# A seventh group of fc2 that is multiplied up in PSUM instead of being computed with three matmuls

## The chip, the cores and the metric

One core of a Trainium2 chip runs the whole program. The metric is the device time of one execution in microseconds (us), median of three runs. Everything is fp32 or fp32r (the same 32 bits as TensorE reads them); no half-precision type is used.

## The reference, cut to what matters

```python
# x: [16, 512, 512]; batch b is x[b]
def cond(x, W1, b1, v, types):                    # attention pooling over masked positions
    scores = tanh(x @ W1 + b1) @ v                # [16, 512]
    p = softmax(where(mask(types), scores[:, None, :], -1e30))
    return (p @ x) / mask.sum(-1)[..., None]      # "pooled", [16, 512, 512]

def ffn(h0):
    h = layernorm(h0) * gamma + beta
    w1 = (fc1_q - 128.0) * fc1_scales             # one scale per 128 rows of K and column
    y = silu(h @ w1 + fc1_bias)                   # [.., 2048]
    w2 = (fc2_q - 128.0) * fc2_scales             # [2048, 512], 16 groups of 128 rows
    return h0 + 0.5 * (y @ w2 + fc2_bias)

out = x + ffn(cond(x, ...))
```

The part that the change touches is `y @ w2`: a sum over 16 groups k of 128 rows, where group k has its own scale for every one of the 512 output columns.

## The kernel before

**Batches and slots.** The 16 batches run one after the other in function `ffn(b, ...)`, which every engine has in its own form. A batch is 32 slots, i = 0 to 31. In slot i TensorE does two fc1 steps (one quarter c of the contraction for two columns k of y, of the batch and, near its end, of the next one), then the preparation steps that stand in its plan for the slot, then two fc2 steps: group k = i // 2 for row blocks r = 0, 1 (even slot) or r = 2, 3 (odd slot). The sums of fc2 stay in four PSUM banks, `z_ps[0]` to `z_ps[3]`, for the whole batch.

**Exact and inexact groups.** A matmul in fp32r takes a value whose mantissa is short without loss. y is split into `y_hi` and `y_lo` (ScalarE line 570 rounds, VectorE line 967, `split_y`, subtracts). The codes minus 128 times a power of two are short as well. For the groups in the list `WHOLE` the weight is held in such a form: the mantissa of the column's scale is left out, w2_hi alone is exact, and a row block needs two matmuls (lines 1213 and 1216). After the group, VectorE multiplies the four banks by the quotient of this group's mantissas and those of the next group in `WHOLE` (line 976, `rescale_z`; the last quotient carries the factor 0.5). Each group in between is scaled relative to the next one in `WHOLE`, which isn't a power of two, so its weight is split as well and a row block needs three matmuls (line 1215 multiplies with `w2_lo`). Before the change `WHOLE` is 0, 3, 5, 9, 10, 11; so six groups have two matmuls and ten have three, and there are 24 operations of line 976 per batch.

**What waits for a rescale.** The rescale of group k is in VectorE's slots 2k + 1 (blocks 0 and 1) and 2k + 2 (blocks 2 and 3), ahead of the slot's preparation steps. TensorE's fc2 of group k + 1 waits for it block by block (line 1211). VectorE waits for the matmuls of the block (semaphores `z_part` and `fc2_done`).

**Preparation of the next batches.** `cond_steps` puts the attention pooling and layernorm of batch b + 1 and b + 2 into the slots, by the plans `PE_PLAN`, `ACT_PLAN` and `DVE_PLAN`. Those around the change, for batch b + 1: PZ0 to PZ3 on TensorE in slots 12 to 15 (line 1148 has the last matmul of each) are the pooled rows, four row blocks; ScalarE moves each out (line 631, slots 12 to 15). POOL adds it to x (line 492). VectorE has the splits of x XS2 and XS3 with the statistics LN0 and LN1 in slots 13 and 14, LN2 in slot 15 (line 903), and in slot 16 LN3, then RSTD (lines 907 to 918, a chain of short operations that each wait for the one before) and H (line 923, four normalisations). After H POOL adds the bias (line 500), SP's queue moves the rows to their transposed place (line 441), and VectorE turns them in slot 24. The low half of y for group k is VectorE's split in slot 15 for k = 8, in slot 17 for k = 9, in slot 19 for k = 10, first in the slot in each case. TensorE's fc2 of a group waits for it (line 1207), and ScalarE's silu of k + 2 waits for the split of k (line 652).

**Batch 0** is different: the plan for the batch after it is four slots later (`DELAY`), and `DVE_LATE` and `ACT_LATE` add the making of the weights in pieces: D2 computes fc2's weight of a unit of `UNITS2` (line 956), W2 rounds it on ScalarE (line 670), L2 subtracts for `w2_lo` (line 961), D1 makes fc1's (line 951). A unit in `WHOLE` has D2 alone. Batch 15 prepares nothing.

**Tables.** POOL computes in the prologue the units by which the weights are scaled (`SEGMENTS`, line 539: groups k0 to k1 relative to group k) and the quotients (line 542), and SP stores them in DRAM and loads them back spread over the partitions: the first three quotients into `z_ratio`, the rest into the buffer `e1[1]` once fc1's weights of the second quarter are made (line 433). In batch 0 the first operation of a rescale waits for its load (line 975).

Every engine runs its instructions in the order written. Waits are semaphores.

Of the kernel before, what the change touches and what calls it, by code (L numbers as in the profile page):

```python
# [18 lines left out]
def build(nc, x, itok, cond_w, cond_b, cond_v, gamma, beta, fc1_q, fc1_s, fc1_b, fc2_q, fc2_s, fc2_b, out):  # L19
# [3 lines left out]
    ND = D // P  # L23
    NF = F // P
    UNITS1 = ((0, 2), (2, 3), (3, 4), (4, 6), (6, 8), (8, 10), (10, 12), (12, 16))
    UNITS2 = ((0, 1), (1, 2), (2, 3), (3, 4), (4, 5), (5, 6), (6, 8), (8, 9), (9, 12), (12, 16))
    WHOLE = (0, 3, 5, 9, 10, 11)
    EARLY = 3
    SEGMENTS = ((1, 3, 3), (4, 5, 5), (6, 9, 9))
    NZ = NJ * len(WHOLE)  # L30
    NROWS = 2 * ND + NF + 2 + ND * NF
    NG = NF // ND
# [11 lines left out]
    with ExitStack() as ctx:  # L44
        def sb(name, shape, dt=F32):
            return ctx.enter_context(nc.sbuf_tensor(name, shape, dt))

        def sem(name):
            return ctx.enter_context(nc.semaphore(name))
# [83 lines left out]
        z_ratio = sb("z_ratio", [P, EARLY, D])  # L133
        z_ratios = [z_ratio[:, j, :] for j in range(EARLY)] + [e1[1][:, j, :] for j in range(len(WHOLE) - EARLY)]
        units_dram = nc.dram_tensor("units_dram", [NF + len(WHOLE), D], F32, kind="Internal").ap()
        QC = 2 * Q
        NC = D // QC
        s2_c, m2_c, i2_c = (h_rows[0:QC, 1 + n, 0:NF * NC].rearrange("p (k j) -> p k j", k=NF) for n in range(3))
        u2_c = h_rows[0:QC, 0, 0:(NF + len(WHOLE)) * NC].rearrange("p (k j) -> p k j", j=NC)

# [33 lines left out]
        def bank(name):  # L174
# [24 lines left out]
        w1_unit = {k0: sem(f"w1_unit{k0}") for k0, _ in UNITS1}  # L199
        w2_unit = {k0: sem(f"w2_unit{k0}") for k0, _ in UNITS2}  # L200
        xt_tr = sem("xt_tr")
# [83 lines left out]


        DVE_LATE = {0: [("L2", 1), ("D1", 4)], 1: [("D2", 2)], 2: [("D2", 3)], 3: [("L2", 2)], 4: [("D1", 6), ("D2", 4)],
                    5: [("D2", 5)], 6: [("L2", 4)], 7: [("D1", 8)], 8: [("D2", 6)], 10: [("L2", 6)], 11: [("D1", 10)], 12: [("D2", 8)],
                    14: [("L2", 8)], 15: [("D1", 12)], 16: [("D2", 9)], 19: [("D2", 12)], 22: [("L2", 12)]}
        ACT_LATE = {2: [("W2", 2)], 5: [("W2", 4)], 9: [("W2", 6)], 13: [("W2", 8)], 20: [("W2", 12)]}  # L290

# [23 lines left out]
        def z_count(b, k, r):  # L315

            return b * NZ + WHOLE.index(k) * NJ + r + 1

        def z_part_count(b, k, r):

            return b * (NZ - len(WHOLE)) + WHOLE.index(k) * (NJ - 1) + r + 1

# [29 lines left out]
        def w2_views(k0):  # L352

            part = slice(k0, dict(UNITS2)[k0])
            return tuple(t[:, part, :] for t in (q2, s2, w2_hi, w2_lo))
# [114 lines left out]
        def _(pool):  # L470
# [39 lines left out]
            def step(ins):  # L510
                steps[0] += 1
                ins.then_inc(tok_step, 1)
                pool.wait_ge(tok_step, steps[0])
# [23 lines left out]
            pool.wait_ge(masks2, 1)  # L537
            for k0, k1, k in SEGMENTS:
                step(g.tensor_tensor(u2_c[:, k0:k1, :], s2_c[:, k0:k1, :], i2_c[:, k:k + 1, :].to_broadcast([QC, k1 - k0, NC]), ALU.mult))
# [763 lines left out]
```

## Time and profile before

| | |
|---|---|
| median of 3 runs | 1328.56 us (1328.5 to 1328.77) |
| profiled execution, own time | 1328.0 us |
| its span | 1326.2 us |
| mean granted TensorE clock | 0.995 |
| matmul records of TensorE | 5859 |
| line 1215 (fc2 with w2_lo) | 640 matmuls, 390 ns each as shown |
| line 976 (rescale) | 384 operations, 690 ns (192) and 687 ns (192) |
| ScalarE's share of the span | 76% |
| POOL's share of the span | 15% |

The span is the time from the first to the last instruction, the execution's own time has 1.8 us around it. A matmul's shown duration overlaps with the next one's, so what one costs is read from the distance of starts. The first rescales of the table read `z_ratio`, the others `e1[1]`.

### The profile page before, as it was taken

Reading aid. Unit: us, or ns where it says so; the run is one execution under the profiler, and the core shown is the slowest. Engines: PE = TensorE matmul, PEld = TensorE weight load, DVE = VectorE, ACT = ScalarE, POOL = GpSimd, SP = SyncE. Lnnn points to the kernel's source line nnn. Section 1 sums busy time; section 2 is a strip of 40 time slices with the busy share of each in tenths; the row PEclk is TensorE's granted clock in tenths of the full one; section 3 lists DMA queues with packets and bytes.
Section 4 is the critical chain, followed back from the end, with each engine's and each line's share of the span. In section 5 each row is a group of like instructions: output and inputs, shape, how many; then the busy total and the mean of one; then the engine's idle time right before and its main releaser. Section 6 shows DMA issues by size and latency. Waiting matters only on the chain.

```text
span 1326.2 us, 20218 instructions
## 1 busy us (share of the span) xinstructions
PE 1291.6 (97%) x5859; PEld 992.7 (75%) x5859; DVE 1067.3 (80%) x2063; ACT 1009.1 (76%) x1661; POOL 200.0 (15%) x166
## 2 busy tenths in 40 slices
PE   7887999999999999999999999999999999999999
PEld 5565877777777777777777777777777777777787
DVE  6899788888788787888888788888888888888744
ACT  3676788877788787787877788877788877787875
POOL 3303011030300203011030301203021030301100
PEclk9998999999999999999999999999999999999999
DMA  8962103131140312313131130313213131230100
GB/s 237 221 214 32 65 9 56 65 64 65 27 102 3 64 65 47 84 16 64 49 64 66 33 96 1 65 65 54 75 17 78 36 64 64 37 91 1 32 32 32
DMA packets 274235, 84.54 MB, mean 64 GB/s; under 512 B 250026, under 2 KB 250692, under 8 KB 273604
## 3 DMA queue, kind: packets, MB, share of 16 engines
q1 hardware_dynamic: 272944, 82.96, 26.3%
q8 instruction: 64, 1.05, 0.3%
q14 instruction: 55, 0.45, 0.1%
q10 hardware_dynamic: 1172, 0.08, 0.1%
HBM read 51.47 MB, written 16.86 MB: 52 GB/s over the span
## 4 chain that ended last, share of the span: by engine, by line
PE 74%; DVE 12%; ACT 6%; issue 4%; SPq 2%; DMA 1%; ACTq 0%; DVEq 0%
PE y_ps L1184 14%; PE z_ps L1213 14%; PE y_ps L1185 13%; PE z_ps L1216 13%; PE z_ps L1215 8%; SPq L441 2%; DVE scratch L923 2%; ACT y_ps L659 2%; ACT L602 1%; PE a_ps L1143 1%; PE a_ps L1094 1%; PE a_ps L1148 1%; PE a_ps L1145 1%; PE a_ps L1144 1%; PE a_ps L1095 1%
## 5 line engine op out<-in xcount | busy, mean ns | idle before, releaser
L659 ACT ACTIVATE y_ps<-y_ps,ratio 128x512 f32<-128x512 f32 x768 | 474.1, 657 | 151.6 <-PE y_ps L1185 149.3
L1213 PE MATMUL z_ps<-w_hi,y_hi 128*128 128x512 f32 x1024 | 414.2, 405 | 11.4 <-DVE z_ps L976 7.3
L1184 PE MATMUL y_ps<-hT_hi,w 128*128 128x512 f32 x1016 | 409.3, 403 | 5.6 <-ACT y_ps L659 4.5
L1216 PE MATMUL z_ps<-w_hi,y_lo 128*128 128x512 f32 x1024 | 400.8, 391 | 0.0
L1185 PE MATMUL y_ps<-hT_lo,w 128*128 128x512 f32 x1016 | 397.6, 391 | 0.0
L967 DVE TENSOR_TENSOR y_lo<-y_f,y_hi 128x512 fp32r<-128x512 f32 x256 | 199.6, 780 | 149.2 <-ACT y_hi L570 148.1
L1213 PEld LDWEIGHTS z_ps<-w_hi,y_hi 128*128 128x128 f32 x1024 | 192.9, 188 | 84.5 <-issue 22.8
L1184 PEld LDWEIGHTS y_ps<-hT_hi,w 128*128 128x128 f32 x1016 | 191.1, 188 | 84.6 <-ACT y_ps L659 32.3
L1215 PE MATMUL z_ps<-w_lo,y_hi 128*128 128x512 f32 x640 | 249.8, 390 | 0.0
L653 ACT ACTIVATE y_f<-y_ps,vec_cols,mant 128x512 f32<-128x512 f32 x256 | 185.3, 775 | 77.3 <-PE y_ps L1185 73.2
L492 POOL TENSOR_TENSOR x<-x,scratch 128x512 f32<-128x512 f32 x64 | 91.7, 1435 | 946.6 <-ACT scratch L631 946.6
L1216 PEld LDWEIGHTS z_ps<-w_hi,y_lo 128*128 128x128 f32 x1024 | 193.1, 189 | 39.6 <-issue 0.2
L1185 PEld LDWEIGHTS y_ps<-hT_lo,w 128*128 128x128 f32 x1016 | 191.6, 189 | 34.3
L570 ACT ACTIVATE y_hi<-y_f 128x512 fp32r<-128x512 f32 x256 | 160.4, 627 | 1.3 <-PE z_ps L1216 1.3
L1215 PEld LDWEIGHTS z_ps<-w_lo,y_hi 128*128 128x128 f32 x640 | 120.3, 188 | 26.7 <-issue 3.4
L976 DVE TENSOR_TENSOR z_ps<-z_ps,z_ratio 128x512 f32<-128x512 f32 x192 | 122.3, 690 | 0.5
L976 DVE TENSOR_TENSOR z_ps<-z_ps,e 128x512 f32<-128x512 f32 x192 | 119.2, 687 | 0.0
L500 POOL TENSOR_TENSOR x<-x,b2h 128x512 f32<-128x512 f32 x64 | 94.1, 1499 | 80.6 <-DVE scratch L923 70.1
L903 DVE BATCH_NORM_STATS2 stats<-scratch 128x6 f32<-128x512 f32 x64 | 44.0, 688 | 26.3 <-ACT scratch L631 26.3
L631 ACT ACTIVATE scratch<-a_ps,columns 128x512 f32<-128x512 f32 x64 | 44.1, 688 | 22.6 <-DVE columns L895 18.4
L643 ACT ACTIVATE h_rows<-h_rows,vec_cols 128x512 f32<-128x512 f32 x56 | 45.7, 817 | 12.8 <-DVE h_rows L930 12.8
L821 DVE TENSOR_TENSOR xs_lo<-x,xs_hi 128x512 fp32r<-128x512 f32 x60 | 41.5, 692 | 2.0
(209 smaller groups left out, 1163.3 us busy)
## 6 DMA issues: line engine op xcount, KB each, us to landing
x<-in_x_dram SPq DMA_DIRECT2D x64, 256.0 KB, 3.2
out_dram<-x SPq DMA_DIRECT2D x64, 256.0 KB, 2.5
x_cols<-in_x_dram SPq DMA_DIRECT2D x240, 64.0 KB, 2.2
h_cols<-scratch SPq DMA_DIRECT2D x224, 64.0 KB, 2.1
fc_codes<-in_L_ffn_fc_q_dram SPq DMA_DIRECT2D x8, 1024.0 KB, 12.7
fc_scaled<-units_dram SPq DMA_DIRECT2D x4, 1024.0 KB, 17.7
e<-powers_dram SPq DMA_DIRECT2D x3, 1024.0 KB, 15.3
h_rows<-powers_dram SPq DMA_DIRECT2D x1, 1024.0 KB, 11.1
```

What stands on the lines that cost most here:

```text
L492: nc.gpsimd.tensor_tensor(xt[p][:, J, :], xt[p][:, J, :], pooled[J], ALU.add).then_inc(res_added, 1)
L500: nc.gpsimd.tensor_tensor(xt[p][:, J, :], xt[p][:, J, :], b2h[:], ALU.add).then_inc(bias_added, 1)
L570: return nc.scalar.activation(o, i, ACT.Copy)
L653: nc.scalar.activation(y_f[k % 2][:], y_ps[k % 2][:], ACT.Silu, bias=b1[:, k:k + 1], scale=mant[:, (ND - 1) * NF + k:(ND - 1) * NF + k + 1 ...
L659: nc.scalar.activation(y_ps[k % 2][:], y_ps[k % 2][:], ACT.Copy, scale=ratio[:, c * NF + k:c * NF + k + 1]).then_inc(scaled, 1)
L967: v.tensor_tensor(y_lo[k % 2][:], y_f[k % 2][:], f32(y_hi[k % 2][:]), ALU.subtract).then_inc(split_done, 1)
L976: v.tensor_tensor(z_ps[r][:], z_ps[r][:], z_ratios[WHOLE.index(k)], ALU.mult).then_inc(z_scaled, 1)
L1184: mm(o, w, hT_hi[:, c, :], start=(c == 0), stop=False, skip_group_check=True)
L1185: last = mm(o, w, hT_lo[:, c, :], start=False, stop=True, skip_group_check=True)
L1213: mm(z_ps[r][:], y_hi[k % 2][:, rows], w2_hi[:, k, :], start=(k == 0), stop=False, skip_group_check=True)
L1215: mm(z_ps[r][:], y_hi[k % 2][:, rows], w2_lo[:, k, :], start=False, stop=False, skip_group_check=True)
L1216: last = mm(z_ps[r][:], y_lo[k % 2][:, rows], w2_hi[:, k, :], start=False, stop=(k == NF - 1 or k in WHOLE), skip_group_check=True)
```

## The change

Group 7 joins `WHOLE`. The unit of groups 6 and 7 is cut in two, since 7 now needs no `w2_lo`; group 6 is now scaled relative to group 7, and group 8 alone relative to 9. In batch 0, VectorE makes the weight of group 7 in slot 9. By `WHOLE`, TensorE leaves out line 1215 for group 7, VectorE rescales the four banks in slots 15 and 16, TensorE's fc2 of group 8 waits for that, POOL computes one more scale row and one more quotient, and the second load of quotients has four rows instead of three.

```diff
-    UNITS2 = ((0, 1), (1, 2), (2, 3), (3, 4), (4, 5), (5, 6), (6, 8), (8, 9), (9, 12), (12, 16))
-    WHOLE = (0, 3, 5, 9, 10, 11)
+    UNITS2 = ((0, 1), (1, 2), (2, 3), (3, 4), (4, 5), (5, 6), (6, 7), (7, 8), (8, 9), (9, 12), (12, 16))
+    WHOLE = (0, 3, 5, 7, 9, 10, 11)
     EARLY = 3
-    SEGMENTS = ((1, 3, 3), (4, 5, 5), (6, 9, 9))
+    SEGMENTS = ((1, 3, 3), (4, 5, 5), (6, 7, 7), (8, 9, 9))
...
         DVE_LATE = {0: [("L2", 1), ("D1", 4)], 1: [("D2", 2)], 2: [("D2", 3)], 3: [("L2", 2)], 4: [("D1", 6), ("D2", 4)],
-                    5: [("D2", 5)], 6: [("L2", 4)], 7: [("D1", 8)], 8: [("D2", 6)], 10: [("L2", 6)], 11: [("D1", 10)], 12: [("D2", 8)],
+                    5: [("D2", 5)], 6: [("L2", 4)], 7: [("D1", 8)], 8: [("D2", 6)], 9: [("D2", 7)], 10: [("L2", 6)], 11: [("D1", 10)], 12: [("D2", 8)],
```

## Rows read from the trace of the kernel before

**Rows 1.** The page, busy us, share of the span and instructions of each engine.

```profile
PE 1291.6 (97%) x5859; PEld 992.7 (75%) x5859; DVE 1067.3 (80%) x2063; ACT 1009.1 (76%) x1661; POOL 200.0 (15%) x166
```

**Rows 2.** The page, the chain that ended last, by engine.

```profile
PE 74%; DVE 12%; ACT 6%; issue 4%; SPq 2%; DMA 1%; ACTq 0%; DVEq 0%
```

**Rows 3.** Waits of the span: who waited for whom, us, times, longest.

```profile
PEld z_ps L1213 <- DVE y_lo L967: 12.1, 15, 4.4
```

**Rows 4.** Timeline of VectorE in batch 7: start, us, engine, line, operation, count.

```profile
668.13 0.69 DVE L967 TENSOR_TENSOR y_lo<-y_f,y_hi 128x512 fp32r<-128x512 f32 x1
668.74 0.69 DVE L903 BATCH_NORM_STATS2 stats<-scratch 128x6 f32<-128x512 f32 x1
671.14 0.69 DVE L903 BATCH_NORM_STATS2 stats<-scratch 128x6 f32<-128x512 f32 x1 [1.71 <-ACT scratch L631]
...
674.66 1.92 DVE L923 TENSOR_SCALAR scratch<-scratch,mv,columns 128x512 f32<-128x512 f32 x4
676.49 0.68 DVE L967 TENSOR_TENSOR y_lo<-y_f,y_hi 128x512 fp32r<-128x512 f32 x1
678.69 1.43 DVE L967 TENSOR_TENSOR y_lo<-y_f,y_hi 128x512 fp32r<-128x512 f32 x1 [1.52 <-ACT y_hi L570]
680.04 2.48 DVE L976 TENSOR_TENSOR z_ps<-z_ps,e 128x512 f32<-128x512 f32 x4
```

**Rows 5.** Timeline of ScalarE in the same batch, the copy of pooled block 3.

```profile
670.35 0.69 ACT L631 ACTIVATE scratch<-a_ps,columns 128x512 f32<-128x512 f32 x1
```

**Rows 6.** Timeline of TensorE, from slot 16 to the first fc2 of slot 18.

```profile
671.51 0.39 PE L1184 MATMUL y_ps<-hT_hi,w 128*128 128x512 f32 x1
...
676.72 0.39 PE L1185 MATMUL y_ps<-hT_lo,w 128*128 128x512 f32 x1
677.23 0.50 PE L1213 MATMUL z_ps<-w_hi,y_hi 128*128 128x512 f32 x1
```

**Rows 7.** VectorE's LN3 in batches 1, 12 and 14, with the idle time before it.

```profile
196.72 0.69 DVE L903 BATCH_NORM_STATS2 stats<-scratch 128x6 f32<-128x512 f32 x1 [1.73 <-ACT scratch L631]
...
1067.44 0.69 DVE L903 BATCH_NORM_STATS2 stats<-scratch 128x6 f32<-128x512 f32 x1 [1.80 <-ACT scratch L631]
...
1225.22 0.69 DVE L903 BATCH_NORM_STATS2 stats<-scratch 128x6 f32<-128x512 f32 x1 [1.70 <-ACT scratch L631]
```

**Rows 8.** Timeline of VectorE, a pair of rescales and the operation behind it.

```profile
659.41 1.29 DVE L976 TENSOR_TENSOR z_ps<-z_ps,z_ratio 128x512 f32<-128x512 f32 x2
660.61 0.28 DVE L891 TENSOR_TENSOR scratch<-a_ps,ident_q 128x128 f32<-128x128 f32 x1
```

**Rows 9.** Timeline of POOL in batch 7, the four additions of the bias.

```profile
676.72 5.81 POOL L500 TENSOR_TENSOR x<-x,b2h 128x512 f32<-128x512 f32 x4 [4.31 <-DVE scratch L923]
```

**Rows 10.** Timeline of VectorE in batch 0: weights of groups 6 and 7 and of 8.

```profile
84.73 1.22 DVE L956 SCALAR_TENSOR_TENSOR fc_scaled<-fc_codes,fc_scaled 128x1024 f32<-128x1024 int32 x1
...
90.50 1.22 DVE L961 TENSOR_TENSOR w_lo<-fc_scaled,w_hi 128x1024 fp32r<-128x1024 f32 x1
...
101.44 0.68 DVE L961 TENSOR_TENSOR w_lo<-fc_scaled,w_hi 128x512 fp32r<-128x512 f32 x1
```

**Rows 11.** Timeline of TensorE in batch 0, the matmul behind the longest gap.

```profile
128.19 0.76 PE L1213 MATMUL z_ps<-w_hi,y_hi 128*128 128x512 f32 x1 [4.04 <-DVE z_ps L976]
```

**Rows 12.** Timeline of SP's queue: issue of the second load of quotients.

```profile
73.25 0.52 SPq L401 DMA_DIRECT2D e<-units_dram  x1
```

**Rows 13.** DMA issues of the page's kind: count, KB each, us to landing.

```profile
e<-units_dram SPq DMA_DIRECT2D x1, 768.0 KB, 16.6
```

**Rows 14.** Timeline of POOL in the prologue, five of the six quotients.

```profile
15.42 1.39 POOL L542 TENSOR_TENSOR h_rows<-h_rows 64x8 f32<-64x8 f32 x5
```

**Rows 15.** Waits of TensorE's loads from 1240 us to the end.

```profile
PEld y_ps L1184 <- ACT y_ps L659: 0.7, 2, 0.4
```

**Rows 16.** Busy us (count) by engine in two stretches, then granted clock and DMA.

```profile
43.00:45.00 2.00, 0.13 (x2) 0.00 (x0) 2.00 (x4) 1.29 (x2) 0.00 (x0) 1.00 1.09 424
...
128.00:129.00 1.00, 0.81 (x2) 0.75 (x3) 1.00 (x3) 0.82 (x2) 1.00 (x2) 0.50 0.00 0
```

## The prediction, on record before the changed kernel ran

> **What bounds the kernel now.** I read four views, each for one question.
>
> The page's busy line comes first: TensorE 97% of the span, VectorE 80% [rows 1]. It suggests that taking matmuls away is worth money and that VectorE has room, and both have to be checked where the change lands. The chain that ended last gives TensorE 74% and VectorE 12% [rows 2]: the end is not set by matmuls alone, in some place it runs through VectorE.
>
> The waits name the place: TensorE's load for line 1213, an fc2 matmul, waited for VectorE's line 967, the low half of y, 15 times, 12.1 us in all, 4.4 us of it once [rows 3]. Fifteen is the number of batches that prepare a following one. So once per batch TensorE runs out of work at an fc2 step because the split of y is late.
>
> VectorE's timeline in batch 7 shows why [rows 4]. Slots 15 to 17 go: split of y(8) at 668.13, statistics of row block 2 (LN2) at 668.74, then an idle stretch of 1.71 us, LN3 at 671.14, the 17 short operations of RSTD, four normalisations from 674.66, and only then the split of y(9) at 676.49. LN3 waits for ScalarE's copy of the last pooled block (670.35 plus 0.69, so 671.04) [rows 5]. On TensorE the last fc1 matmul of slot 18 starts at 676.72 and fc2's k = 9 could start 0.23 later, but starts at 677.23: a loss of 0.28 us [rows 6]. From LN3 on, every step to that matmul is VectorE's, back to back. This pattern stands in all of batches 1 to 14; the idle stretch before LN3 is 1.70 us at the least and 1.80 at the most [rows 7], 1.74 in the mean of the 14.
>
> **The change part by part.** *Four matmuls per batch go.* fc2's k = 7 loses its w2_lo matmul, one for each row block: two in slot 14, two in slot 15, 64 in all. 23 matmul starts lie between 671.51 and 676.72, so one costs 0.227 us, and four 0.91 us [rows 6]; the 390 ns shown for one overlap with the next. The two of slot 14 come behind block PZ2 and ahead of PZ3, so PZ3, its copy and the earliest start of LN3 come 0.45 earlier. The two of slot 15 come behind PZ3 and move no step of that chain.
>
> *Four rescales per batch come in.* They stand on VectorE's queue in slot 15, between y(8)'s split and LN2, and at the head of slot 16, ahead of LN3, RSTD, the normalisations and y(9)'s split. A pair of these operations keeps VectorE for 1.20 us until its next one starts (659.41 to 660.61) [rows 8], so four cost 2.40. They find their data: with TensorE 0.45 and then up to 0.91 earlier, k = 7's last matmul is over by about 670.8, while VectorE reaches that row block at about 671.3. TensorE does not wait for them itself, since fc2's k = 8 wants block 0 after fc1 of slot 16 (about 671.5) and blocks 2 and 3 in slot 17, when all four are done.
>
> So LN3 is no longer held by ScalarE, but by VectorE's own queue: 668.13 + 0.61 (y(8)) + 1.20 + 0.72 (LN2, whose end is waited for) + 1.20 = 671.86, against 671.14. That is 2.40 less the idle 1.74, plus 0.03 for the restart behind LN2: **0.7 us later per batch**. The 0.45 that ScalarE gives back is unused. RSTD and the normalisations follow unchanged, y(9)'s split is 0.7 later, and fc2's k = 9 starts at 677.9 instead of 677.23, though TensorE now stands ready at 676.04. All 0.91 saved and 0.7 more are lost in a gap of some 1.9 us. Behind it fc1 of k = 13 needs the silu of k = 11, which waits for the same split (about 678.7, wanted at 679.3): no second stall. Behind the gap everything is shifted alike: ScalarE and VectorE wait for TensorE's results there, and the copy of h to its turned form hangs on the normalisations, which move with the rest. 14 batches: **+9.8 us**.
>
> The POOL engine could spoil this. In [rows 4] y(10)'s split takes 1.43 us instead of 0.69 while POOL adds the bias (676.72 to 682.53) [rows 9], yet the four rescales from 680.04, under the same POOL work, take 2.48, no more than elsewhere. I give the new rescales, which will lie beside POOL's residual adds, the unhindered price. The Trainium skill (SBUF — State Buffer, Who interferes with whom) says that POOL and VectorE lock each other out of a shared port pair when VectorE reads two inputs in SBUF; a rescale reads one input in PSUM, so by it too the price stands, and the trace agrees.
>
> Another rule speaks against the change: the Trainium skill (VectorE: DVE Perf Modes, The DRAIN you can't avoid) says that the next VectorE operation does not start until the pipe is empty. By it each rescale would cost its full 0.69 us, though four of them are shown in 2.48, not 2.76 [rows 4]; the trace does not agree.
>
> *Batch 0* has its preparation four slots later and the weights' making in between; VectorE is its bound there: TensorE waits 4.04 us for a rescale at 128.19 [rows 11]. Four rescales add 2.40 ahead of that. The group (6, 8) falls apart: its w2_lo on VectorE shrinks from two blocks (1.22) to one (0.68), -0.54; its values, 1.22 in one piece, become two pieces of a block, +0.06 [rows 10]. ScalarE's rounding of w2_hi halves, beside other work. Sum **+1.9**, between 0 (if some idle I can't see takes it) and 3 (if an operation more falls under POOL).
>
> *Tables.* The second load of ratios was first wanted in slot 19 and now, with a fourth row, in slot 15, where VectorE arrives at about 102 us [rows 10]. It was issued at 73.25 and took 16.6 us for 768 KB [rows 12, 13]; a third more bytes end it at about 95 at worst: nothing. POOL makes one more scale row and one more ratio ahead of the store of the units, five of the latter in 1.39 us [rows 14], so some 0.6 us more, before loads that are wanted tens of us later: 0, at most 0.6.
>
> *Batch 15* prepares nothing; over its 86 us TensorE's loads waited 0.7 us in all [rows 15], VectorE has room, so the four matmuls are a true gain: **-0.9**.
>
> Sum: 9.8 + 1.9 - 0.9 = +10.8 on the profiled execution's own 1328.0, so 1338.8. The median of the runs shown lies 0.56 above it: **1339.4**.
>
> **The rivals.** *The rescales are free* (other side). Mechanism: VectorE takes them in the idle stretch before LN3. It decides at an added 1.74 us: below it the batch is not longer. For: idle time stands right there, and VectorE's share is 80%. Against: 2.40 is more than 1.74 by the rows. Even with rescales at nothing the gain is not 0.91 but the 0.45 by which PZ3 comes earlier, as the chain from it to y(9) stays: 14 x 0.45 + 0.9 + 0.5 (batch 0) = -7.7, so 1320.9.
>
> *The shift is swallowed later in the batch*, by a wait on something that did not move. Then only batches 0 and 15 count: +1.0, 1329.6. Against: the later waits of [rows 3]'s kind hang on TensorE's own results.
>
> *Full durations* (0.69 per rescale, the pipe emptied between them): 14 x (2.76 - 1.74) + 2.3 - 0.9 = +15.7, 1344.3.
>
> *Port*: one of VectorE's operations per batch falls under a residual add, as y(10)'s does under the bias: 1.43 - 0.69 = 0.74 more, 10.4 in all, 1349.8. Against: the order of POOL's and VectorE's work is kept, except for rescales and LN, which read one SBUF input.
>
> *The clock falls in the new gap.* After the 4.04 us gap of batch 0 the granted clock was 0.50, 1.2 GHz, and the next nine matmuls came every 0.43 us instead of 0.23: some 1.8 us [rows 11, 16]. Fourteen times: +25, 1365. Against: of the 2.00 us from 43 to 45 TensorE was busy 0.13, an idle stretch as long as mine, and the clock stayed at 1.00, 2.4 GHz [rows 16].
>
> **How the numbers follow.** Forecast 0.80 (its own range 1335 to 1343: per batch 0.6 to 0.8, batch 0 from 0 to 3), free rescales 0.05, swallowed 0.04, full durations 0.05, port 0.03, clock 0.03. The range of 8 in 10, 1334.5 to 1344.5, takes in the forecast and full durations. What a measurement of this kernel can tell from no change is 0.2%, 2.7 us: faster 0.05, the same 0.04, slower 0.91.
>
> **What would show it.** In batches 1 to 14 no idle time before LN3, or next to none; four more line-976 operations of 0.69 around it; TensorE's load for line 1213 waiting about 1.7 us for line 967 once a batch (some 25 us in all, 12.1 before); a mean period of 79.8 us from LN3 to LN3, where 13 of them from 196.72 to 1225.22 give 79.1 [rows 7]; VectorE's share up and TensorE's down by its 576 instead of 640 line-1215 matmuls. Wrong, if LN3 still waits for ScalarE (then the rescales cost less), if the wait for line 967 has not grown, if TensorE waits at k = 8 for a rescale, or if the granted clock shows dips once per batch.

## The result, and the profile after

The kernel with the change takes 1343.45 us (median of three, 1342.37 to 1345.97) against 1328.56, a ratio of 1.0113 with an interval of 1.0098 to 1.0128. It is slower, by 14.9 us; 10.8 were forecast. The profiled execution itself took 1342.37 with a span of 1340.6, so the working below explains 1340.6 - 1326.2 = 14.4 us.

The page of the changed kernel, busy line and chain by engine, to be held beside [rows 1, 2]:

```profile
PE 1278.5 (95%) x5795; PEld 981.7 (73%) x5795; DVE 1105.3 (82%) x2128; ACT 1010.6 (75%) x1661; POOL 203.0 (15%) x168
...
PE 47%; DVE 25%; ACT 12%; issue 8%; SPq 6%; DMA 2%; ACTq 0%; DVEq 0%
...
L1215 PE MATMUL z_ps<-w_lo,y_hi 128*128 128x512 f32 x576 | 224.7, 390 | 0.0
```

The 64 matmuls are gone (5859 to 5795 in all; 576 are left of line 1215's 640). The busy line alone would let one expect a gain: TensorE has 13 us less work, VectorE stands at 82%. The chain that ended last says where the gain went: TensorE's share of it fell from 74% to 47%, VectorE's doubled to 25%, and SP's queue, 2% before, has 6%.

The waits of the same execution (who waited for whom: us in all, times, longest), beside [rows 3]:

```profile
PEld z_ps L1213 <- DVE y_lo L967: 33.7, 15, 3.8
PE z_ps L1213 <- DVE y_lo L967: 25.8, 15, 1.8
DVE h_rows L930 <- DMA h_cols<-scratch: 2.7, 7, 0.6
DVE stats L903 <- ACT scratch L631: 2.0, 4, 0.8
```

In the first row TensorE's load waits for y's low half, 33.7 us where it was 12.1, still 15 times. The second row is the matmul itself, 25.8 us. The prediction put about 1.7 us per batch and some 25 us in all on the load; that size fits the matmul's wait, while the load, which is ready before its matmul, waits longer. The last row is the other side: LN3 no longer waits for ScalarE in batches 1 to 14. The row for the DMA, VectorE's wait for the moves of h, was 0.3 us in two waits before.

VectorE's timeline in batch 7 (start, us, engine, line, operation, count, then the idle time before it), to be laid on [rows 4]:

```profile
676.78 0.69 DVE L967 TENSOR_TENSOR y_lo<-y_f,y_hi 128x512 fp32r<-128x512 f32 x1
677.39 1.29 DVE L976 TENSOR_TENSOR z_ps<-z_ps,e 128x512 f32<-128x512 f32 x2
678.59 0.68 DVE L903 BATCH_NORM_STATS2 stats<-scratch 128x6 f32<-128x512 f32 x1
679.30 1.30 DVE L976 TENSOR_TENSOR z_ps<-z_ps,e 128x512 f32<-128x512 f32 x2
680.51 0.68 DVE L903 BATCH_NORM_STATS2 stats<-scratch 128x6 f32<-128x512 f32 x1
...
684.03 1.91 DVE L923 TENSOR_SCALAR scratch<-scratch,mv,columns 128x512 f32<-128x512 f32 x4
685.86 0.68 DVE L967 TENSOR_TENSOR y_lo<-y_f,y_hi 128x512 fp32r<-128x512 f32 x1
687.97 1.52 DVE L967 TENSOR_TENSOR y_lo<-y_f,y_hi 128x512 fp32r<-128x512 f32 x1 [1.43 <-ACT y_hi L570]
...
699.14 2.49 DVE L930 STREAM_TRANSPOSE h_rows<-h_cols 128x512 f32<-128x512 f32 x4 [0.25 <-DMA h_cols<-scratch]
```

From y(8)'s split to LN3 it is 680.51 - 676.78 = 3.73 us, where it was 3.01: +0.72. The 1.71 us of idle time ahead of LN3 are gone, and from LN3 to y(9)'s split it is 5.35 us as before. TensorE's timeline shows what that does at fc2's k = 9, beside [rows 6]:

```profile
684.47 0.39 PE L1185 MATMUL y_ps<-hT_lo,w 128*128 128x512 f32 x1
686.59 0.50 PE L1213 MATMUL z_ps<-w_hi,y_hi 128*128 128x512 f32 x1 [1.73 <-DVE y_lo L967]
```

TensorE could have gone on 0.23 behind 684.47. The gap is 1.89 us; it was 0.28. (A gap here is the distance of two starts less 0.23; the idle time shown in brackets is some 0.16 less.)

**Where the 14.4 us are.** The four normalisations (H, line 923) are a fixed point of each batch. VectorE's timelines have them in batches 0, 1 and 14; first the kernel before:

```profile
124.91 1.92 DVE L923 TENSOR_SCALAR scratch<-scratch,mv,columns 128x512 f32<-128x512 f32 x4
...
200.24 1.92 DVE L923 TENSOR_SCALAR scratch<-scratch,mv,columns 128x512 f32<-128x512 f32 x4
...
1228.75 1.92 DVE L923 TENSOR_SCALAR scratch<-scratch,mv,columns 128x512 f32<-128x512 f32 x4
```

and the changed one:

```profile
126.92 1.92 DVE L923 TENSOR_SCALAR scratch<-scratch,mv,columns 128x512 f32<-128x512 f32 x4
...
203.78 1.91 DVE L923 TENSOR_SCALAR scratch<-scratch,mv,columns 128x512 f32<-128x512 f32 x4
...
1243.71 1.91 DVE L923 TENSOR_SCALAR scratch<-scratch,mv,columns 128x512 f32<-128x512 f32 x4
```

| stretch | before | after | difference | forecast |
|---|---|---|---|---|
| start to H in batch 0 | 124.91 | 126.92 | +2.01 | +1.9 |
| to H in batch 1 | 75.33 | 76.86 | +1.53 | +0.7 |
| 13 periods, to H in batch 14 | 1028.51 | 1039.93 | +11.42 | +9.1 |
| to the end | 97.45 | 96.89 | -0.56 | -0.9 |

The sum is +14.4. The changed kernel's mean period is 79.99 us.

### The profile page after: what moved, and what is told of

Same layout as the page of the kernel before. It is cut to its first block, busy times and chain, and to the rows that moved or that the text cites. A ratio compares the mean times of both kernels' runs of the same rounds, so it can differ in the third digit from the quotient of the medians.

```text
span 1340.6 us, 20211 instructions
## 1 busy us (share of the span) xinstructions
PE 1278.5 (95%) x5795; PEld 981.7 (73%) x5795; DVE 1105.3 (82%) x2128; ACT 1010.6 (75%) x1661; POOL 203.0 (15%) x168
## 4 chain that ended last, share of the span: by engine, by line
PE 47%; DVE 25%; ACT 12%; issue 8%; SPq 6%; DMA 2%; ACTq 0%; DVEq 0%
PE y_ps L1184 9%; PE z_ps L1213 9%; PE z_ps L1216 9%; PE y_ps L1185 9%; DVE z_ps L976 6%; PE z_ps L1215 6%; SPq L441 6%; ACT y_ps L659 4%; DVE stats L903 3%; ACT y_hi L570 3%; DVE y_lo L967 2%; DVE scratch L923 2%; DVE xs_hi L820 1%; ACT L602 1%; ACT L653 1%
## 5 line engine op out<-in xcount | busy, mean ns | idle before, releaser
L1213 PE MATMUL z_ps<-w_hi,y_hi 128*128 128x512 f32 x1024 | 413.8, 404 | 33.1 <-DVE y_lo L967 25.8
L1213 PEld LDWEIGHTS z_ps<-w_hi,y_hi 128*128 128x128 f32 x1024 | 192.7, 188 | 105.4 <-DVE y_lo L967 33.7
L1215 PE MATMUL z_ps<-w_lo,y_hi 128*128 128x512 f32 x576 | 224.7, 390 | 0.0
L976 DVE TENSOR_TENSOR z_ps<-z_ps,e 128x512 f32<-128x512 f32 x256 | 160.5, 688 | 0.5
L1215 PEld LDWEIGHTS z_ps<-w_lo,y_hi 128*128 128x128 f32 x576 | 108.2, 188 | 24.2 <-issue 3.4
```

The lines of the kernel that those rows point to most:

```text
L976: v.tensor_tensor(z_ps[r][:], z_ps[r][:], z_ratios[WHOLE.index(k)], ALU.mult).then_inc(z_scaled, 1)
L1213: mm(z_ps[r][:], y_hi[k % 2][:, rows], w2_hi[:, k, :], start=(k == 0), stop=False, skip_group_check=True)
L1215: mm(z_ps[r][:], y_hi[k % 2][:, rows], w2_lo[:, k, :], start=False, stop=False, skip_group_check=True)
```

## The experiments

The theory was that in batches 1 to 14 four rescales (2.40 us) stand ahead of LN3 with only 1.74 us idle there, so that the chain LN3, RSTD, H, y(9), fc2's k = 9 is later and the saved matmul time is waited away at its end. Ratios are to the kernel before, run beside it on the same chip.

**1. The rescales of group 7 left out.** VectorE doesn't do them and TensorE doesn't wait for them; the counts of the semaphore are lowered to fit. The sums of groups 0 to 7 then keep their old unit, so this kernel gives another result and only its time means something.

```diff
-                    if (i - 1) // 2 in WHOLE:
+                    if (i - 1) // 2 in WHOLE and (i - 1) // 2 != 7:
...
-                if k - 1 in WHOLE:
+                if k - 1 in WHOLE and k - 1 != 7:
                     pe.wait_ge(z_scaled, z_count(b, k - 1, r))
```

> The changed kernel without the rescale of group 7 and TensorE's wait for it (64 operations of line 976 left out, so the sums of groups 0 to 7 keep their old unit). Theory, VectorE's queue: LN3 waits again for ScalarE's copy, 0.45 us earlier in the batch than in the kernel before, and TensorE's gap ahead of fc2's k = 9 falls from 1.9 to about 0.7 us. Per batch -0.45 against the kernel before: about 1321 us, 22 less than the changed kernel, and no more than that, since the chain from PZ3 to the split of y(9) stays. Rival, the saved matmuls are worth their full 0.91 us once the rescales are gone: 1314. Rival, the loss has nothing to do with VectorE's queue: 1343.

Measured: 1319.1 us (1317.93 to 1321.12), ratio 0.9927 (0.9911 to 0.9944). VectorE's LN3 and TensorE's k = 9 in one batch:

```profile
588.81 0.69 DVE L903 BATCH_NORM_STATS2 stats<-scratch 128x6 f32<-128x512 f32 x1 [1.30 <-ACT scratch L631]
...
594.90 0.50 PE L1213 MATMUL z_ps<-w_hi,y_hi 128*128 128x512 f32 x1 [0.57 <-DVE y_lo L967]
```

The forecast was about 1321 us. LN3 waits for ScalarE again, 1.30 us, which is 1.74 less the 0.45 by which the copy of the last pooled block comes earlier, and a gap of 0.73 stays at k = 9, where it was 0.28: half of the 0.91 saved is waited away again, as forecast, and 0.46 is kept. The 13 periods are 8.25 us shorter, 0.63 each; where the 0.17 beyond 0.46 come from was not traced. Against this kernel, the rescales cost some 24 us.

**2. The third matmul kept, the rescales in.** Its operand is `w2_lo` of group 6, so the product is another one.

```diff
-                if k not in WHOLE:
-                    mm(..., w2_lo[:, k, :], ...)
+                if k not in WHOLE or k == 7:
+                    mm(..., w2_lo[:, 6 if k == 7 else k, :], ...)
```

> The changed kernel with a third matmul put back for group 7 (w2_lo of group 6 as its operand, so the product is another one): the rescales alone, nothing saved on TensorE. Theory: in batches 1 to 14 the four matmuls only fill part of TensorE's gap ahead of k = 9, which shrinks from 1.9 to about 1.0 us, and the time stays as in the changed kernel but for 0.9 us in batch 15 and little in batch 0: 1343 to 1346. Rival, each matmul counts 0.227 us: 64 of them, 1358.

Measured: 1346.93 us (1345.82 to 1348.4), ratio 1.0132 (1.0115 to 1.0149), 0.9 above the theory's range. The second pair of rescales on VectorE, and k = 9 on TensorE:

```profile
600.96 1.31 DVE L976 TENSOR_TENSOR z_ps<-z_ps,e 128x512 f32<-128x512 f32 x2 [0.54 <-PE z_ps L1216]
...
608.26 0.50 PE L1213 MATMUL z_ps<-w_hi,y_hi 128*128 128x512 f32 x1 [1.29 <-DVE y_lo L967]
```

With 64 matmuls more, each at least 0.227 us, the kernel is 3.5 us slower than the changed one (2.5 by the ratios) and not 14.5: the gap gives most of them back. Beside the rescales, then, the matmuls taken away buy nearly nothing; without the rescales (experiment 1) they buy 10 of 14.5 us. One step of the forecast missed. It had the gap shrink by all four matmuls, from 1.9 to about 1.0, but it is 1.45 here (608.26 lies 1.68 behind the start before it). With the third matmul kept, the matmuls that the second pair of rescales waits for end later, VectorE waits 0.54 us for them, and LN3 is 0.5 later (602.18 - 597.93 = 4.25 behind the split of y(8), for 3.73). The rescales find their data in time in the changed kernel only because group 7 is shorter there.

**3. y(9)'s split moved ahead of H.** If the wait at k = 9 is the loss, taking the split out from behind the four normalisations should return it. `early9` is true in batches 1 to 14. The move was made in the changed kernel and, as experiment 4, in the kernel before:

```diff
-                    if i % 4 == 1:
+                    if i % 4 == 1 and not (i == 17 and early9):
                         split_y(b, i // 2 + 1)
...
+                        if name == "H" and early9:
+                            split_y(b, 9)
                         steps[name](b + ahead, n, ...)
```

> The changed kernel with the split of y(9) moved in batches 1 to 14 from slot 17 to slot 16, behind RSTD and ahead of the four normalisations (H). The gap ahead of k = 9 should go (to 0.2 us at most). Theory A, a second chain is nearly as long: H, SP's 16 moves of h, VectorE's turn in slot 24, ScalarE's AFFINE, rescale of fc1. H is now 0.6 us later, the turn starts 14.8 to 15.4 us behind H, VectorE idles 2 to 3 us there, and TensorE gets a gap of 2 us and more in slots 24 to 26; the time is 1343 to 1353, no gain. Theory B, only the wait for the split matters: 14 x 1.85 us less, 1317.

> The kernel before with the same move of y(9)'s split. Theory A (H's chain through SP's queue is as long): the gap of 0.28 us goes, H is 0.6 us later, VectorE idles about 0.9 us at the turn in slot 24: 1329 to 1337. Theory B (only the split matters): 14 x 0.28 less, 1324.6.

Measured: 1361.14 us (1357.58 to 1365.88), ratio 1.023 (1.0208 to 1.0252), in the changed kernel, and 1336.29 (1333.89 to 1336.42), 1.0046 (1.003 to 1.0063), in the one before. The gap at k = 9 is gone and both are slower. Experiment 4 lies in its theory's range, 1329 to 1337, experiment 3 above its own, 1343 to 1353. The waits of experiment 3:

```profile
PE y_ps L1187 <- ACT y_ps L659: 37.1, 26, 2.9
DVE h_rows L930 <- DMA h_cols<-scratch: 34.0, 14, 3.0
```

Its timeline in slot 24 of one batch, VectorE's turn and then TensorE:

```profile
627.90 2.49 DVE L930 STREAM_TRANSPOSE h_rows<-h_cols 128x512 f32<-128x512 f32 x4 [2.59 <-DMA h_cols<-scratch]
...
630.57 0.50 PE L1187 MATMUL y_ps<-hT_hi,w 128*128 128x512 f32 x1 [2.54 <-ACT y_ps L659]
...
632.27 0.63 PE L1218 MATMUL z_ps<-w_lo,y_hi 128*128 128x512 f32 x1
```

(Three lines were added, so line 1184 is 1187 here.) The stall has only moved. H is 0.6 us later, TensorE is not held at k = 9, and VectorE comes to slot 24 12.4 us behind H, where it came 14.8 behind. The 16 moves of h_cols, which hang on H, aren't done by then: VectorE's turn waits 2.4 us a batch for them, ScalarE behind it, and TensorE for ScalarE. The wait at k = 9 covered the moves of h. TensorE's idle time in slot 24 is shown as 1.74 to 2.93 us, and in 12 of the 14 batches matmuls of 0.63 at starts 0.43 apart follow, which is 1.2 GHz (the execution's mean granted clock is 0.982). Behind 145 us there are some 84 of them, each 0.20 longer than at full clock: 17 us. The theory's direction held; the clock it had not counted, and without those 17 us this execution (1365.88) would lie within its range.

In experiment 4 the moves are waited for 3.2 us, in 5 batches, and there is one wait more. TensorE's k = 10 waits for the rescale of group 9, which stands behind y(10)'s split, for some 0.4 us in each of the 14 batches. The row has 12.6 us in 18 waits where the kernel before has 7.3 in 4:

```profile
PE z_ps L1216 <- DVE z_ps L976: 12.6, 18, 4.0
```

**5 to 7. The turn of h later.** If slot 24 is too early for the moves, h's turn one slot later (25 to 27, the affine step and the split of h with it) should take the second wait away. 5 is the changed kernel with the early split and the late turn, 6 the kernel before with both, 7 the changed kernel with the late turn alone.

```diff
-        DVE_MOVED = {24: [("TURNH", 0), ("TURNH", 1), ("TURNH", 2), ("TURNH", 3)], 25: [("SPLITH", 0)], ...
+        DVE_MOVED = {25: [("TURNH", 0), ("TURNH", 1)], 26: [("TURNH", 2), ("SPLITH", 0)], ...
```

> The changed kernel with y(9)'s split ahead of H (as in e3_split9_early) and the taking over of h one slot later: VectorE turns in slots 25 to 27 instead of 24, AFFINE and SPLITH each one slot later. Theory, two chains of nearly equal length (split of y(9); H, moves through SP, turn): with both given room the batch is bound by TensorE's matmuls, 79.1 - 0.28 - 0.91 = 77.9 us, with up to 1 us of stalls left in slots 25 to 27 where h is now needed sooner: 1310 to 1326. Rival, VectorE itself is full after the change and some other wait takes the 1.9 us: 1340 and more.

> The kernel before with the same two moves. Theory: only its 0.28 us gap and the few tenths at the turn are to be had, 1324 to 1329. With e5_early_late it prices the change where both chains have room: theory 0.91 us per batch, e5 about 14 us faster than e6; rival (the rescales cost VectorE time that it doesn't have anywhere): e5 no faster than e6.

> The changed kernel with the turn of h one slot later alone (y(9)'s split stays in slot 17). It prices what the predicted 0.72 us per batch left out: in the trace of the changed kernel VectorE waited for h's moves in 7 batches, 0.2 to 0.6 us, and the mean period was 0.88 us longer, not 0.72. Theory: the moves through SP explain the rest, period 79.8, 1340 to 1342, and the gap ahead of k = 9 stays at 1.9 us. Rival, the turn's place doesn't matter: 1343 to 1344; or h now comes too late for the next batch's fc1: slower.

Measured: 5 took 1337.16 us (1335.1 to 1337.82), ratio 1.0055 (1.0038 to 1.0072); 6 took 1355.48 (1354.33 to 1356.43), 1.0195 (1.0178 to 1.0212); 7 took 1356.65 (1355.36 to 1363.1), 1.0204 (1.0187 to 1.0221). The forecasts for 5 and 6 missed, that for 7 too, whose rival (h too late for fc1) came true. The waits of 5, of 6 and of 7:

```profile
PE y_ps L1187 <- DVE hT_lo L942: 21.2, 35, 1.1
...
DVE h_rows L930 <- DMA h_cols<-scratch: 13.7, 14, 1.8
```

```profile
PE y_ps L1187 <- DVE hT_lo L942: 18.4, 28, 0.9
...
PE y_ps L1187 <- issue: 8.0, 5, 1.8
```

```profile
PE z_ps L1213 <- DVE y_lo L967: 26.0, 15, 1.8
PE y_ps L1184 <- DVE hT_lo L942: 18.3, 28, 0.9
```

fc1 of the next batch now finds the split of h late, in all three. There is less than one slot of room: in experiment 5 slot 25 is still too early for the moves, which VectorE waits for in all 14 batches, and already too late for fc1. In experiment 6 the matmul at the start of a pass of the loop comes 8.0 us late in five passes (0.5 us in the kernel before), which nothing here explains. Experiment 7 keeps the wait at k = 9 at 26.0 us and adds 18.3 at fc1. What the three say together: in the changed kernel the early split takes 19.5 us off the late turn (7 to 5), while in the kernel before late turn and early split cost 26.3. And with both in place the change pays, 1337.16 against 1355.48. Its worth belongs to the arrangement round it and not to the matmuls and rescales themselves. Of the kernels that keep all of the work, none beats the kernel before.

**8. The gap filled with idle matmuls.** Six matmuls into a PSUM bank that nobody reads at that time stand ahead of fc2's k = 9. They ask whether the gap costs more than its length, through the clock or in another way.

```diff
+                    if i == 18 and not (is_first(b) or is_last(b)):
+                        pe.wait_ge(pooled_done, (b + 1) * NJ + NJ)
+                        for _ in range(6):
+                            mm(a_ps[0][:], wc_hi[:, 0, :], ..., start=True, stop=True)
```

> The changed kernel with six idle matmuls on a free PSUM bank (1.36 us) in TensorE's gap of 1.9 us in slot 18 of batches 1 to 14. Theory, the gap is a wait for VectorE and the clock doesn't fall in it: time unchanged, 1342.5 to 1345. Rival, the timed runs of the changed kernel (up to 1345.97 at a mean clock of 0.988, the profiled one 1342.37 at 0.996) lose up to 3 us to a clock that falls in these gaps: with the gaps filled every run at about 1342 and a higher clock.

> The changed kernel itself once more, on one chip with the kernel before, e9, e10 and the filler: its time beside theirs. 1341 to 1345, mean period 79.9 to 80.1 us.

> The same kernel as e8_filler, on one chip with the changed kernel. Rival, the clock falls now and then in the 1.9 us gaps: 2 to 3 us faster than e11_after_again and a higher mean clock. Theory, it doesn't: within 1 us of it.

Measured: 1340.46 us (1339.44 to 1340.79), ratio 1.0084 (1.0067 to 1.0101), 2 us below the theory's range. It was run again beside the changed kernel on one chip: 1339.84 (1338.91 to 1342.15), 1.0093 (1.0078 to 1.0107), against 1342.64 (1341.9 to 1344.57), 1.0109 (1.0093 to 1.0125), for the changed kernel, which had 1341 to 1345 as its forecast. The filler is 2.8 us ahead in the medians, where the theory had allowed 1 us and the rival, the clock, 2 to 3. The intervals overlap, so whether it helps at all is unclear. The clock is not what differs in the profiles: no matmul of the changed kernel is slow behind any of its 14 gaps, in either profile, and in the second run of the filler time and granted clock don't go together (1342.15 us at 0.997, 1339.03 at 0.990). What differs in the profiles is the moves of h. A row of the filler's waits, the same in both of its profiles:

```profile
DVE h_rows L930 <- DMA h_cols<-scratch: 1.3, 4, 0.4
```

SP's 16 issues take 11.2 us in the mean with the filler and 11.4 to 11.5 in the changed kernel; half of the batches with it have 10.7, the least that any profile shows. Why they are quicker there stays open. The 13 periods are 1038.8 us in both profiles of the filler. The second profile of the changed kernel has 1.2 us of this wait where the first had 2.7, and 13 periods of 1040.44 us all the same, with one late start of the loop in it (1.76 us of idle time shown). So of the 2.4 us more that the first shows for the moves, 0.9 came again.

**9, 10. Another group instead of 7.** Is it the place? Groups 14 and 13 are multiplied late in the batch, away from LN3. The lines are those of group 14; `UNITS2`, `DVE_LATE` and `ACT_LATE` are changed to fit.

```diff
-    WHOLE = (0, 3, 5, 9, 10, 11)
+    WHOLE = (0, 3, 5, 9, 10, 11, 14)
...
-    SEGMENTS = ((1, 3, 3), (4, 5, 5), (6, 9, 9))
+    SEGMENTS = ((1, 3, 3), (4, 5, 5), (6, 9, 9), (12, 14, 14))
```

> The kernel before with group 14 (in place of group 7) as the seventh in WHOLE: the same 64 matmuls go, the same 64 rescales come, now in VectorE's slots 29 and 30, behind the turning of h and beside the splits of the batch after next, where VectorE stood idle 0.41 + 0.85 + 1.06 us and no chain through SP hangs on it. Theory (what the change costs is the place, the stretch from PZ3 to y(9)'s split): TensorE keeps most of the 0.91 us per batch, 1314 to 1325, faster than before. Rival (VectorE is too full anywhere, at 80%, for 2.4 us more per batch): 1329 and more.

> The same with group 13: rescales in slots 27 and 28, ahead of SPLITH 2 and 3 (the last parts of h, wanted by the next batch's fc1 two slots later) and of the turning of x. VectorE has 0.63 + 0.70 + 0.63 us idle there. Theory of place: the rescales fall on the chain of SPLITH, which the late turn of e7_after_late showed to be close; 1326 to 1345. If only the total of VectorE's idle time counts: as e9_group14, within 3 us.

Measured: 1360.52 us (1359.28 to 1361.59), ratio 1.0241 (1.0225 to 1.0256), with group 14, and 1351.62 (1351.16 to 1352.66), 1.0176 (1.016 to 1.0191), with 13. The theory of place had 1314 to 1325 for group 14 and 1326 to 1345 for 13. Both missed: neither of these two places turns the change into a gain. The waits of the kernel with group 14:

```profile
DVE u_rows L814 <- ACT coef L570: 33.2, 15, 4.9
PE y_ps L1184 <- ACT y_ps L659: 14.8, 35, 0.9
PE y_ps L1184 <- issue: 13.2, 5, 2.8
PE a_ps L1094 <- DVE part_lo L814: 10.0, 15, 0.7
```

and with 13:

```profile
ACT part_hi L570 <- DVE scratch L809: 30.9, 14, 2.3
PE y_ps L1184 <- ACT y_ps L659: 26.0, 34, 1.4
```

In the kernel before the four are 19.4, 4.5, 0.5 and 0.7 us, and with group 13's rows 9.5 and again 4.5. The splits of the attention's sums (lines 809, 814) stand in the last slots; four rescales ahead of them delay another chain, through ScalarE to the same TensorE. A part of group 14's loss has another source: the 13.2 us of "issue" are late starts of the loop, and the granted clock fell behind four of them (last section), some 6 us more. Without these 19 us group 14 would stand near 1342 us, beside group 7 and not behind it. What makes the starts late isn't known, so only group 13 is shown to be a worse place than group 7.

## Why the prediction was right, and where it was short

Step by step, in its order:

- *Rescales ahead of LN3, 0.7 us later per batch*: 0.72 in batch 7. Right, and by the reason given: the idle time is gone, the pair takes 1.20 to its successor (677.39 to 678.59). The ratio of group 7's rescales is read from the other buffer, which changed nothing.
- *A gap of some 1.9 us at k = 9*: 1.82 to 1.93. The 13 gaps from batch 2 to 14 grew by 20.7 us, the saved matmuls are 13 x 0.907 = 11.8, so +8.9, or 0.69 a batch. Right. Experiments 1 and 2 take the two terms apart, and each goes the way that the sum has it.
- *"The copy of h ... hang[s] on the normalisations, which move with the rest"*: here the step fell short. It took the later part of the batch to be without cost because it shifts alike. VectorE does: it comes to the turn 14.8 us behind H in the mean, before and after. But the moves land just before that, and SP's issuing of them varies. SP's queue in batch 7, before and after:

```profile
676.61 11.12 SPq L441 DMA_DIRECT2D h_cols<-scratch  x16
```

```profile
685.97 11.71 SPq L441 DMA_DIRECT2D h_cols<-scratch  x16
```

  Both begin 1.95 us behind H; in the mean of 14 batches they take 11.28 before and 11.53 after. With next to no margin the 0.25 us more is waited for: 2.7 us in seven batches against 0.3 in two. In this execution that is the difference between 0.69 and 0.88 per batch (13 x 0.19 = 2.5). The single periods bear it out. In batches 4, 8, 9 and 10 the turn doesn't wait for the moves in either kernel, and the period is longer by 0.77, 0.64, 0.73 and 0.66, the forecast 0.7 in the mean. In batches 6 and 13, where the turn waits 0.45 and 0.59 us after the change and not at all before, it is longer by 1.18 and 1.37. Whether the change itself makes the issues slower stays open.
- *Batch 0, +1.9*: +2.0 to its H. What was not counted comes behind: as before, matmuls at half the clock follow on the gap, but 12 of them 0.43 apart instead of 8 (the prediction counted nine [rows 11, 16], of which the first lies 0.56 ahead of the next), and the stretch to H of batch 1 is 0.8 longer than the 0.7 counted. Windows of one microsecond in the kernel before (length; busy us of PE, PEld, DVE, ACT, POOL; granted clock, DMA share, GB/s):

```profile
125.00:126.00 1.00, 0.00 (x0) 0.00 (x0) 1.00 (x3) 0.00 (x0) 0.00 (x0) 0.77 0.82 129
...
132.00:133.00 1.00, 1.00 (x5) 0.77 (x5) 1.00 (x2) 0.64 (x1) 1.00 (x1) 0.81 0.00 0
```

  and in the changed one:

```profile
129.00:130.00 1.00, 0.00 (x0) 0.00 (x0) 1.00 (x3) 0.47 (x1) 1.00 (x1) 0.65 0.25 38
...
136.00:137.00 1.00, 1.00 (x7) 0.83 (x6) 1.00 (x2) 0.57 (x1) 1.00 (x1) 0.93 0.00 0
```

  A window of 0.77 is at half the clock for 0.46 of its length. So it falls at 125.54 before and at 129.30 after, and rises at 132.38 and 136.14: 6.84 us at the lower level in both. TensorE's gap ends at 128.19 before and at 130.19 after, so 4.19 us of the slow stretch are work before and 5.95 after; the 1.76 more at half the clock lose 0.88 us. The fall is later by 3.76 us and the gap's end by 2.00, so the gap hides less of it. With the half of the slow stretch taken off, the way from one H to the other is 0.65 us longer than before, and the forecast 0.7 holds there too.
- *Batch 15, -0.9*: -0.56 from H of batch 14 to the end. TensorE's last matmuls do come 0.88 earlier, as forecast; from the last matmul to the end, where the result is stored, it is 3.96 us instead of 3.69.
- *The sum*: +10.8 forecast, +14.4 found: 0.1 in batch 0, 0.8 behind it, 2.3 in the 13 periods, 0.3 at the end. The median lies 1.1 above the profiled execution; the other two executions show a granted clock of 0.988 and 0.990 where the profiled one has 0.996, and were not profiled, so that part stays unplaced. The result is inside the range given, and 0.5 us outside the likeliest case's own. The main term came out by its mechanism. That the moves of h cost no more than 0.19 us a batch is luck: they had no margin, and the sum put nothing on them.

Of the rivals, *full durations* comes nearest in number (1344.3) and is still wrong: LN3 would be 1.02 + 0.03 us later, and is 0.72. A pair of rescales takes 1.20 us to its successor, not 2 x 0.69. The section of the Trainium skill that the prediction names for this rival (VectorE: DVE Perf Modes, The DRAIN you can't avoid) says further that a next operation that isn't held starts earlier; the trace agrees with that, with 0.60 us from one rescale's start to the next. *Port*: POOL's two last residual adds run beside both new pairs, which take 1.29 and 1.30 as elsewhere:

```profile
677.10 1.52 POOL L492 TENSOR_TENSOR x<-x,scratch 128x512 f32<-128x512 f32 x1 [1.97 <-ACT scratch L631]
679.32 1.29 POOL L492 TENSOR_TENSOR x<-x,scratch 128x512 f32<-128x512 f32 x1 [0.70 <-ACT scratch L631]
```

By the Trainium skill (SBUF — State Buffer, Who interferes with whom) an operation of VectorE with at most one SBUF input doesn't contend with POOL, and one with two does when POOL reads SBUF; the trace agrees, with 1.52 for y(10)'s split beside POOL's bias and 0.69 for a split alone. *Free rescales* is refuted by experiment 1, *swallowed* by the period, 79.99 us where it was 79.12. *The clock falls in the new gap*: not once in the 28 gaps of the two profiled executions, though the last section shows how near it is.

## What to carry to other kernels

In this kernel, an operation put ahead of a chain on VectorE's in-order queue cost its length less the idle time just before that chain's head; read that idle time and its releaser, not the engine's share, which said 80% here. What is taken off the other engine ahead of the point where it waits for the chain mostly lengthens its wait. And where several chains end within some tenths of a microsecond of each other, as k = 9, the moves of h and fc1 of the next batch do here, removing one wait buys no more than the distance to the next: measure the margin of each before moving any.

## What was not expected of the hardware

- **Gaps near 2 us and the clock.** Gaps of 1.8 to 1.9 us (1.66 to 1.78 of idle time shown) left the granted clock at full in both profiles of the changed kernel, 28 of 28. In experiment 7 the same gap, 1.65 to 1.78 us of idle time, was followed by the fall 3 times in 14. TensorE's timeline at the first of them:

```profile
207.92 0.50 PE L1213 MATMUL z_ps<-w_hi,y_hi 128*128 128x512 f32 x1 [1.77 <-DVE y_lo L967]
...
209.40 0.63 PE L1185 MATMUL y_ps<-hT_lo,w 128*128 128x512 f32 x1
```

  and the window of one microsecond there, with the granted clock at 0.50:

```profile
209.00:210.00 1.00, 1.00 (x4) 0.81 (x3) 0.71 (x1) 0.26 (x1) 1.00 (x2) 0.50 0.43 71
```

  In experiment 3, with 1.74 to 2.93, it was 12 of 14. So near 2 us a wait costs either its own length or 1.4 us more (7 matmuls at 0.20), and which of the two is not decided by its length alone: in experiment 7 three stretches shown as 1.77 had it, while a fourth of 1.77 and one of 1.78 were spared.
- **The loop's start on TensorE.** The first matmul of a pass of the loop comes late by "issue" in most kernels by nothing or 0.2 to 0.6 us. With group 14 it was 2.4 to 2.8 us in five passes, and the clock fell behind four of them:

```profile
397.26 0.49 PE L1184 MATMUL y_ps<-hT_hi,w 128*128 128x512 f32 x1 [2.38 <-issue]
```

  Experiment 6 has five of 1.5 to 1.8 us without a fall of the clock, the changed kernel's second profile has one of 1.76. What makes them long isn't known.
- **SP's issues of one and the same 16 moves** took from 10.7 to 12.3 us, and in one execution (experiment 4) too. Where a transfer's issue is on a chain, this spread is the least margin to leave.
